# Adding the channel products over four pairs on GpSimd, with fewer sums on TensorE, another load order and a last group in halves

## The chip, the cores and the metric

The kernel runs on the eight cores of one Trainium2 chip. A time is that of the slowest core in microseconds (us), for one execution on the device. Two runs of the kernel before gave 272.38 and 271.97 us, median 272.17 us. The profiled execution, a third one, took 274.48 us, and its slowest core (core 4) spans 272.7 us from its first to its last instruction. The engines are called PE (TensorE, the matrix engine), DVE (VectorE), ACT (ScalarE), POOL (GpSimd) and SP (SyncE, which here only issues DMAs).

## The reference

For x of shape (2, 2048, 2048), read as two entries of 2048 channels by 2048 positions, the reference computes

```
xn  = (x - mean) / sqrt(var + 1e-5)                      # over the positions
q   = transpose(xn, (2, 0, 1))                           # position, entry, channel
p   = softmax(einsum('lnc,lmc->lnm', q, q) / sqrt(2048)) # 2 x 2 per position
s   = xn + transpose(einsum('lnm,lmc->lnc', p, q))
base   = xn @ W_base.T + b_base
weights = sparsemax(xn @ W_router.T + b_router)          # 8 experts
h      = xn @ lora_A (8 experts, rank 16)
out    = x + s * silu(base + sum_e weights_e * h_e @ lora_B_e)
```

With two entries the softmax needs two numbers per position, both sums over all 2048 channels: the sum of e*e and of x0*e, where x0 and x1 are the normalised rows of the two entries and e = x1 - x0.

## The kernel before

Four groups of 512 channels by two halves of the positions give the eight cores. A core owns 512 channels of both entries: 8 tiles of 128 rows, 0 to 7. For these it computes the matrix products. The sums over channels need all 2048 channels, so it also reads the other 24 tiles, and of those only the statistics (both halves of a row) and the products (its own half of the positions) are needed. Tiles 2p and 2p+1 are pair p: the same channels of the two entries. There are 16 pairs, of which 0 to 3 are owned.

A tile is loaded as two transfers of 512 KB, `load_own(t)` (its own half of the positions, a ring of 10 buffers) and `load_rest(t)` (a ring of 5). DVE, or for 7 tiles ACT, makes mean and variance (`stats`, `row_sums`, `row_squares`); POOL turns them into 1/sqrt and shift in a chain of eight or nine tiny instructions (`factors`). Owned tiles are then normalised (tiles 0 and 1 by DVE, the rest by ACT), transposed on PE in four pieces (`transposes`), and split into a high and a low f16 part, `yt_hi` by ACT (`tile_hi`) and `yt_lo` by DVE (`tile_lo`). Weights W come in 8 blocks of two halves (`load_w`), are squared and summed on ACT (`squares`), their sum is totalled on PE (`total`), turned into a power of two on DVE (`block_scale`), and split by ACT (`weights_hi`) and DVE (`weights_lo`). Sixteen groups f of 128 outputs by 512 tokens are computed on PE, each by 48 matmuls of `base(f)` and 3 of `lora(f)`; `gate(f)` on ACT is the silu.

`products(p)` on DVE makes e in the buffer of x1 and x0*e in that of x0; For pairs that are not owned ACT first normalises x0 (`entry0(p)`). `diff_squared(p)` on ACT squares e. `fold(r)` on POOL adds the two results of pair 2r to those of pair 2r+1 (two adds of 128x1024), and `reduce(r)` on PE sums the result over the partitions by a matmul with ones into one bank, `red`, 8 times in all. After the last one `dots` transposes the sums on PE and `weights_of_entries` on DVE makes the two softmax numbers. Only then the end begins: for each f, `put_together` on POOL (yt_hi + yt_lo), `difference`, `half_s` and `times_gate` on DVE, and an addition of x on POOL or DVE (`add_x`), then a store.

The order on each engine is written out by hand as a list of calls, as is SP's list of DMAs. Every engine works its list in order and waits on semaphores; SP too, so that a load whose buffer is not free holds back all loads behind it. A buffer of the own ring comes free when `fold` has read it, for an even pair, or after `reduce`, for an odd one; a buffer of the rest ring after the transposes or the statistics; a W buffer when `weights_lo` has read the half block two before.

Of the kernel before, what the change touches and what calls it, by code (L numbers as in the profile page):

```python
# [15 lines left out]
def build(nc, x_nat, w_t, a_t, r_t, lora_b, bias_t, b_router, x_t, out_t):  # L16
# [26 lines left out]
    Q = 32  # L43
    EPS = 1e-5
# [14 lines left out]
    with ExitStack() as ctx:  # L59
# [3 lines left out]
        def sem(name):  # L63
            return ctx.enter_context(nc.semaphore(name))
# [32 lines left out]
        nmean = sb("nmean", [P, TILES])  # L97
# [6 lines left out]
        nmr = sb("nmr", [P, TILES])  # L104
        off0 = sb("off0", [P, PAIRS])
        EV = 2 + OB
        ssq = sb("ssq", [P, 2 + 3 * OB])
# [34 lines left out]
        s_a = sem("s_a")  # L142
# [89 lines left out]

        def tokens(tb):
            return slice(tb * CH, (tb + 1) * CH)

        def wait_stats(engine, t):
# [3 lines left out]
            if by_act:  # L240
                engine.wait_ge(s_amv, by_act)

# [6 lines left out]
        def _(sp):  # L249
            def load_own(t):  # L250
                before = t - XRING
                if before >= 0:
                    if before // 2 % 2 == 0:
                        sp.wait_ge(s_fold, 2 * (before // 4) + before % 2 + 1)
                    else:
                        sp.wait_ge(s_red, before // 4 + 1)
# [19 lines left out]
            def load_a():  # L276
                sp.dma_start(a_raw, a_t).then_inc(s_a, 16)
                sp.dma_start(r_raw, r_t).then_inc(s_a, 16)
# [9 lines left out]
            def load_xt(f):  # L288
                ob, tb = groups[f]
                if f < FRING:  # L290
                    sp.wait_ge(s_red, PAIRS // 2)
# [4 lines left out]
            def store(f):  # L296
# [3 lines left out]
                else:  # L300
                    sp.wait_ge(s_ov, f - len([k for k in pool_adds if k < f]) + 1)
                sp.dma_start(out_t[ob][:, tokens(tb)], final(f)[1]).then_inc(s_st[f % FRING], 16)
# [8 lines left out]
            load_w(0, 1)  # L311
            load_w(1, 0)
            load_w(1, 1)
            load_own(2)
            load_rest(2)
            load_own(3)
            load_rest(3)
            load_w(2, 0)
            load_vectors()
            load_own(4)  # L320
            load_own(5)
            load_w(2, 1)
            load_rest(4)
            load_rest(5)
            load_rest(6)
            load_b(1)
            load_rest(7)
            load_own(6)
            load_w(3, 0)
            load_own(7)  # L330
            load_rest(8)
            load_own(8)
            load_own(9)
            load_w(3, 1)
            load_rest(9)
            load_own(10)
            load_rest(10)
            load_own(11)
            load_w(4, 0)
            load_own(12)  # L340
            load_w(4, 1)
            load_own(13)
            load_rest(11)
            load_rest(12)
            load_rest(13)
            load_own(14)
# [1131 lines left out]
```

## Time and profile before

| what | value |
|---|---|
| time, median of 2 | 272.17 us (271.97 to 272.38) |
| profiled execution, its time | 274.48 us |
| its span on core 4 | 272.7 us |
| spans of the eight cores | 264.4 to 272.7 us |
| busy: PE, DVE, ACT, POOL | 237.0, 227.4, 163.6, 133.3 us |
| DMA | 52.25 MB, mean 192 GB/s |

The profile page gives busy time by engine, then a table of 40 slices of the span, then groups of instructions by line with the idle time of the engine just before them and what ended that idle time. The timeline of an engine lists its instructions in order of time; a bracket at a row's end is the idle time before it and who ended it. Busy times of PE overlap a little, since ends of matmuls are modelled.

### The profile page before, as it was taken

The page shows a single profiled execution, that of the slowest core. Times are in us where ns is not written, and L with a number is a line of the kernel's source. Part 1 is how long each engine was busy: PE and PEld are TensorE (multiplying, and loading weights), DVE is VectorE, ACT ScalarE, POOL GpSimd, SP SyncE. Part 2 cuts the span into 40 slices and gives each one's busy share as a digit, 9 for nine tenths or more (in the row PEclk, how much of TensorE's full clock was granted, in tenths as well). Part 3 has the DMA queues.
Part 4 walks back from the last instruction along what each step waited for, and adds up shares of the span by engine and source line. Part 5 has one row for each costly group of instructions (what it writes and reads, how often), then busy time and mean ns, then how long its engine had stood idle before and what let it go on. Part 6 is the DMA issues. An engine that isn't in the chain of part 4 may idle for free.

```text
span 272.7 us, 4153 instructions; the slowest of 8 cores (264.4 to 272.7 us)
## 1 busy us (share of the span) xinstructions
PE 237.0 (87%) x1390; PEld 133.7 (49%) x1390; DVE 227.4 (83%) x386; ACT 163.6 (60%) x273; POOL 133.3 (49%) x239
## 2 busy tenths in 40 slices
PE   0056999699997999958999999999988999999992
PEld 0145889499975636423434434443433444444441
DVE  0578797899999968985999378997597999999992
ACT  1379689585897958768996997948574510101101
POOL 2220043237500670781981646689678633894520
PEclk9999999799999999979999999999999999999999
DMA  6999449999549999689899999995001036835352
GB/s 204 254 296 360 142 142 249 267 172 312 171 111 158 274 163 275 195 155 340 252 241 326 153 224 287 172 326 203 2 0 38 0 118 150 287 142 138 96 181 89
DMA packets 17013, 52.25 MB, mean 192 GB/s; under 512 B 2144, under 2 KB 2400, under 8 KB 16864
## 3 DMA queue, kind: packets, MB, share of 16 engines
q1 hardware_dynamic: 16992, 51.99, 69.4%
q8 instruction: 11, 0.18, 0.3%
q14 instruction: 10, 0.08, 0.1%
HBM read 47.78 MB, written 4.19 MB: 191 GB/s over the span
## 4 chain that ended last, share of the span: by engine, by line
PE 41%; DVE 19%; POOL 15%; DMA 9%; DVEq 6%; issue 5%; ACT 4%; SPq 0%; POOLq 0%
PE z L1303 11%; PE z L1304 11%; PE z L1305 11%; DMA xo<-x_nat 6%; POOL xo L483 5%; DVE bn L836 4%; PE tp L1220 4%; DMA xr<-x_nat 3%; DVE yt_lo L894 3%; DVE xo L981 2%; DVEq L980 2%; POOL rsq L458 2%; DVE xo L974 2%; DVEq L838 2%; POOL rsq L462 2%
## 5 line engine op out<-in xcount | busy, mean ns | idle before, releaser
L1303 PE MATMUL z<-yt_hi,w_hi 128*128 128x512 f16 (+1 forms) x288 | 103.4, 359 | 0.2 <-DVE w_lo L884 0.2
L1304 PE MATMUL z<-yt_lo,w_hi 128*128 128x512 f16 (+1 forms) x288 | 103.1, 358 | 0.0
L1305 PE MATMUL z<-yt_hi,w_lo 128*128 128x512 f16 (+1 forms) x288 | 103.0, 358 | 0.0
L483 POOL TENSOR_TENSOR xo<-xo 128x1024 f32<-128x1024 f32 x16 | 38.5, 2427 | 46.4 <-DVE xo L981 23.4
L1303 PEld LDWEIGHTS z<-yt_hi,w_hi 128*128 128x128 f16 x288 | 28.6, 99 | 31.7 <-issue 5.8
L1305 PEld LDWEIGHTS z<-yt_hi,w_lo 128*128 128x128 f16 x288 | 28.4, 99 | 27.6 <-issue 0.6
L662 ACT ACTIVATE g<-z,bias,unscale 128x512 f32<-128x512 f32 x16 | 12.0, 768 | 49.4 <-PE z L1314 49.4
L1304 PEld LDWEIGHTS z<-yt_lo,w_hi 128*128 128x128 f16 x288 | 28.5, 99 | 26.3 <-issue 0.3
L836 DVE BATCH_NORM_STATS2 bn<-xo 128x6 f32<-128x512 f32 x50 | 31.5, 672 | 8.8 <-DMA xo<-x_nat 8.8
L836 DVE BATCH_NORM_STATS2 bn<-xr 128x6 f32<-128x512 f32 x50 | 31.9, 679 | 4.7 <-DMA xr<-x_nat 4.7
L453 POOL TENSOR_SCALAR ve<-mv 128x2 f32<-128x2 f32 (+1 forms) x20 | 7.7, 386 | 48.2 <-DVE mv L839 38.7
L995 DVE SCALAR_TENSOR_TENSOR xo<-xo,hp 128x256 f32<-128x256 f32 x32 | 26.6, 871 | 0.0
L1240 PE MATMUL hb<-a_hl,yt_hi 128*128 128x272 f16 x128 | 25.3, 294 | 0.8 <-DVE scale L855 0.8
L631 ACT ACTIVATE yt_hi<-tp 128x512 f16<-128x512 f32 x32 | 18.1, 592 | 11.8 <-PE tp L1220 11.7
L1242 PE MATMUL hb<-a_hl,yt_lo 128*128 128x136 f16 x128 | 24.6, 232 | 0.0
L1220 PE MATMUL tp<-ident,xo 128*128 128x128 f32 x64 | 10.5, 312 | 15.1 <-DVE xo L875 15.1
L499 POOL TENSOR_TENSOR xo<-xo,xr 128x512 f32<-128x512 f32 x11 | 15.8, 1447 | 15.4 <-DVE xo L1001 10.3
L884 DVE SCALAR_TENSOR_TENSOR w_lo<-w_raw,scale,w_hi 128x1024 f16<-128x1024 f32 (+1 forms) x20 | 23.0, 1163 | 0.0
L493 POOL TENSOR_TENSOR xo<-yt_hi,yt_lo 128x512 f32<-128x512 f16 x16 | 19.9, 1268 | 5.1 <-DMA out_t<-xo 3.9
L652 ACT ACTIVATE xo<-xo 128x1024 f32<-128x1024 f32 x16 | 16.5, 1051 | 9.1 <-DVE xo L981 7.8
L894 DVE TENSOR_TENSOR yt_lo<-tp,yt_hi 128x512 f16<-128x512 f32 x32 | 20.0, 669 | 0.4 <-ACT yt_hi L631 0.4
L647 ACT ACTIVATE xo<-xo,off,rstd 128x1024 f32<-128x1024 f32 x12 | 14.7, 1233 | 9.1 <-POOL off L472 9.1
(116 smaller groups left out, 380.0 us busy)
## 6 DMA issues: line engine op xcount, KB each, us to landing
xo<-x_nat SPq DMA_DIRECT2D x32, 512.0 KB, 10.6
xr<-x_nat SPq DMA_DIRECT2D x32, 512.0 KB, 10.6
w_raw<-w_t SPq DMA_DIRECT2D x16, 512.0 KB, 11.2
xr<-x_t SPq DMA_DIRECT2D x16, 256.0 KB, 4.0
out_t<-xo SPq DMA_DIRECT2D x16, 256.0 KB, 2.7
g<-a_t SPq DMA_DIRECT2D x1, 1024.0 KB, 8.0
b_pre<-lora_b SPq DMA_DIRECT2D x1, 320.0 KB, 10.8
b_pre<-lora_b SPq DMA_DIRECT2D x1, 192.0 KB, 14.0
```

The costliest lines, as they stand in the source:

```text
L483: q.tensor_tensor(second, second, first, ALU.add).then_inc(s_fold, 1)
L493: q.tensor_tensor(final(f)[1], yt_hi[:, ob, tokens(tb)], yt_lo[:, ob, tokens(tb)], ALU.add)\
L836: v.bn_stats(bn[:, slot, c, :], chunks(t, CH)[c])
L884: v.scalar_tensor_tensor(out=w_lo[:, b % WRING, part], in0=w_raw[:, b % RAWRING, part], scalar=one, in1=w_hi[:, b % WRING, part], op0=ALU. ...
L894: v.tensor_tensor(yt_lo[part], tp[i % TPBANKS][:, :].rearrange("p (k r) -> p k r", k=4), yt_hi[part], ALU.subtract).then_inc(s_lo, 1)
L995: v.scalar_tensor_tensor(out=y, in0=d, scalar=hp[:, n * OB + ob:n * OB + ob + 1], in1=y, op0=ALU.mult, op1=ALU.add).then_inc(s_s, 1)
L1220: last = nc.tensor.transpose(tp[i % TPBANKS][:, a * P:(a + 1) * P], chunk, ident[:, :])
L1240: mm(hb[:, 0:2 * AUG], yt_hi[:, k, t * P:(t + 1) * P], a_hl[:, k, :, :].rearrange("p h r -> p (h r)"), start=(k == 0), stop=False)
L1242: last = mm(hb[:, 0:AUG], yt_lo[:, k, t * P:(t + 1) * P], a_hl[:, k, 0, :], start=False, stop=(k == KB - 1))
L1303: mm(out, w_hi[:, w, ks], yt_hi[:, k, cols], start=(k == 0 and half != 1), stop=False)
L1304: mm(out, w_hi[:, w, ks], yt_lo[:, k, cols], start=False, stop=False)
L1305: mm(out, w_lo[:, w, ks], yt_hi[:, k, cols], start=False, stop=False)
```

## The change

`fold(p)` now adds pair p to pair p+1 for three of each four pairs, so the sum of four pairs stands in the last one: 12 folds (24 adds of 128x1024) in place of 8 folds (16 adds), each waiting for the one before it in its four, and `reduce` runs 4 times in place of 8. A buffer of the first three pairs of a four comes free after its fold, one of the fourth after `reduce`.

For tiles that are not owned, `factors` loses one tiny instruction (the mean is no longer negated; DVE's second product instruction subtracts in place of adding).

The load order begins with tile 0, tile 1, then lora_A in two halves (with one semaphore each), then W; before, lora_A stood between tile 0 and tile 1. Tile 2 now stands between the halves of W's blocks, and tile 4 ahead of block 2. The last group of outputs, f = 15, is computed, gated, multiplied, added and stored in two halves of 256 tokens, the second half in another bank. The lists of PE, DVE, ACT, POOL and SP are written in a new order almost throughout. What the work is stays the same in all else.

```diff
-            load_a()
             load_own(1)
             load_rest(1)
+            load_a(0)
+            load_a(1)
             load_w(0, 0)
...
-            def fold(r):
-
-                for n, (ready, count) in enumerate(((s_e, 2 * r + 2), (s_dsq, 2 * r + 2))):
-                    pool.wait_ge(ready, count)
-                    first, second = own_cols(4 * r + n), own_cols(4 * r + 2 + n)
+            def fold(p):
+
+                for n, ready in enumerate((s_e, s_dsq)):
+                    pool.wait_ge(ready, p + 2)
+                    if p % FOLD:
+                        pool.wait_ge(s_fold, folds_before(p) - 1 + n)
+                    first, second = own_cols(2 * p + n), own_cols(2 * p + 2 + n)
                     q.tensor_tensor(second, second, first, ALU.add).then_inc(s_fold, 1)
...
             def reduce(r):
 
+                last_pair = FOLD * (r + 1) - 1
                 for n in range(2):
-                    pe.wait_ge(s_fold, 2 * r + n + 1)
+                    pe.wait_ge(s_fold, folds_before(last_pair) - 1 + n)
...
-            weights_lo(7, 0)
             difference(3)
...
-            base(15, 0, 16)
-            lora(15)
+            base(15, 0, 16, half=0)
+            lora(15, half=0)
+            base(15, 0, 16, half=1)
+            lora(15, half=1)
```

DVE at its start (BN_STATS and BN_AGGR are `stats`, the TENSOR_SCALAR with rstd is `normalise` of a half tile, L894 and L924 are `tile_lo`). Before:

```order
L836 BN_STATS bn<-xo 128x6 x2
L836 BN_STATS bn<-xr 128x6 x2
L839 BN_AGGR mv<-bn 128x2
L875 TENSOR_SCALAR xo<-xo,rstd,nmr 128x1024
L875 TENSOR_SCALAR xr<-xr,rstd,nmr 128x1024
L836 BN_STATS bn<-xo 128x6 x2
```

Now:

```order
L866 BN_STATS bn<-xo 128x6 x2
L866 BN_STATS bn<-xr 128x6 x2
L869 BN_AGGR mv<-bn 128x2
L866 BN_STATS bn<-xo 128x6 x2
L866 BN_STATS bn<-xr 128x6 x2
L869 BN_AGGR mv<-bn 128x2
L905 TENSOR_SCALAR xo<-xo,rstd,nmr 128x1024
```

The statistics of tile 1 moved ahead of the normalisation of tile 0.

DVE in the third four of pairs, around the scale of W's block 5 (the four rows from `tot<-hb` to `scale`); L979 and L981, now L1009 and L1011, are the two instructions of `products`. Before, from the last half of `weights_lo(4)` on:

```order
L882 SCALAR_TENSOR_TENSOR b_lo<-b_pre,scale,b_hi 128x128
L884 SCALAR_TENSOR_TENSOR w_lo<-w_raw,scale,w_hi 128x1024
L848 TENSOR_REDUCE tot<-hb 128x1
L850 TENSOR_SCALAR half_exp<-tot 128x1
L854 TENSOR_SCALAR unscale<-half_exp 128x1
L855 TENSOR_SCALAR scale<-half_exp 128x1
L979 SCALAR_TENSOR_TENSOR xo<-xo,rstd 128x1024
L981 SCALAR_TENSOR_TENSOR xo<-xo,nmr 128x1024
L979 SCALAR_TENSOR_TENSOR xo<-xo,rstd 128x1024
L981 SCALAR_TENSOR_TENSOR xo<-xo,nmr 128x1024
```

Now:

```order
L912 SCALAR_TENSOR_TENSOR b_lo<-b_pre,scale,b_hi 128x128
L914 SCALAR_TENSOR_TENSOR w_lo<-w_raw,scale,w_hi 128x1024
L1009 SCALAR_TENSOR_TENSOR xo<-xo,rstd 128x1024
L1011 SCALAR_TENSOR_TENSOR xo<-xo,mr 128x1024
L866 BN_STATS bn<-xo 128x6 x2
L1009 SCALAR_TENSOR_TENSOR xo<-xo,rstd 128x1024
L1011 SCALAR_TENSOR_TENSOR xo<-xo,mr 128x1024
L878 TENSOR_REDUCE tot<-hb 128x1
L880 TENSOR_SCALAR half_exp<-tot 128x1
L884 TENSOR_SCALAR unscale<-half_exp 128x1
L885 TENSOR_SCALAR scale<-half_exp 128x1
```

Both products and half a tile's statistics moved ahead of the scale, which waits for PE.

POOL at its last four of pairs: the rows of one `factors` call (for pair 15) stand between the folds (L483, now L504). Before:

```order
L483 TENSOR_TENSOR xo<-xo 128x1024 x2
L453 TENSOR_SCALAR ve<-mv 128x2
L454 TENSOR_SCALAR nmean<-mv 128x2
L458 TENSOR_TENSOR rsq<-ve,mhalf 128x2
L460 TENSOR_TENSOR rsq<-rsq 128x2
L462 TENSOR_TENSOR rsq<-rsq,ve 128x2
L464 TENSOR_SCALAR rsq<-rsq 128x2
L466 TENSOR_TENSOR rstd<-rsq 128x2
L468 TENSOR_TENSOR nmr<-nmean,rstd 128x2
L472 TENSOR_TENSOR off<-nmr 128x1
L483 TENSOR_TENSOR xo<-xo 128x1024 x2
```

Now:

```order
L504 TENSOR_TENSOR xo<-xo 128x1024 x2
L472 TENSOR_SCALAR ve<-mv 128x2
L476 TENSOR_TENSOR rsq<-ve,mhalf 128x2
L478 TENSOR_TENSOR rsq<-rsq 128x2
L480 TENSOR_TENSOR rsq<-rsq,ve 128x2
L482 TENSOR_SCALAR rsq<-rsq 128x2
L484 TENSOR_TENSOR rstd<-rsq 128x2
L489 TENSOR_TENSOR mr<-mv,rstd 128x2
L491 TENSOR_TENSOR off<-mr 128x1
L504 TENSOR_TENSOR xo<-xo 128x1024 x4
```

Four adds follow the last factors where two stood.

## Rows read from the trace of the kernel before

**Rows 1.** The page's busy time (share of the span) and instructions, by engine.
```profile
PE 237.0 (87%) x1390; PEld 133.7 (49%) x1390; DVE 227.4 (83%) x386; ACT 163.6 (60%) x273; POOL 133.3 (49%) x239
```

**Rows 2.** Stretches: length, busy us (instructions) of PE, PEld, DVE, ACT, POOL; clock, DMA.
```profile
40.00:55.00 15.00, 12.28 (x98) 10.80 (x97) 12.24 (x22) 11.01 (x19) 5.51 (x17) 0.89 0.97 256
110.00:130.00 20.00, 15.67 (x74) 6.99 (x72) 16.12 (x42) 15.78 (x31) 12.31 (x21) 0.91 0.84 224
190.00:210.00 20.00, 17.70 (x88) 7.51 (x87) 14.35 (x19) 12.29 (x20) 14.04 (x16) 1.00 0.04 14
```

**Rows 3.** Timeline of DVE up to 160 us: start, length, instruction [idle before, its releaser].
```profile
12.01 0.81 DVE L875 TENSOR_SCALAR xo<-xo,rstd,nmr 128x1024 f32<-128x1024 f32 x1 [2.78 <-POOL nmr L468]
...
48.35 1.29 DVE L836 BATCH_NORM_STATS2 bn<-xr 128x6 f32<-128x512 f32 x2 [2.52 <-DMA xr<-x_nat]
...
100.88 1.29 DVE L836 BATCH_NORM_STATS2 bn<-xr 128x6 f32<-128x512 f32 x2 [2.14 <-DMA xr<-x_nat]
...
125.50 0.69 DVE L943 TENSOR_TENSOR hwt_lo<-tp,hwt_hi 128x512 f16<-128x512 f32 x1 [2.66 <-ACT hwt_hi L643]
...
157.70 0.16 DVE L848 TENSOR_REDUCE tot<-hb 128x1 f32<-128x3 f32 x1 [5.23 <-PE hb L1257]
```

**Rows 4.** ACT's first work on lora_A, and SP's issue of three rest halves, tile 4's first.
```profile
11.19 1.91 ACT L563 ACTIVATE junk<-g 128x2048 bf16<-128x2048 f32 x1 [9.19 <-DMA g<-r_t]
...
38.86 2.27 SPq L267 DMA_DIRECT2D xr<-x_nat  x3
```

**Rows 5.** Timelines of POOL (three folds), of DVE beside them, and of ACT (`entry0(15)`).
```profile
155.24 4.67 POOL L483 TENSOR_TENSOR xo<-xo 128x1024 f32<-128x1024 f32 x2
164.99 4.70 POOL L483 TENSOR_TENSOR xo<-xo 128x1024 f32<-128x1024 f32 x2 [5.08 <-DVE xo L981]
...
199.65 5.69 POOL L483 TENSOR_TENSOR xo<-xo 128x1024 f32<-128x1024 f32 x2 [4.03 <-DVE xo L981]
...
158.62 2.38 DVE L979 SCALAR_TENSOR_TENSOR xo<-xo,rstd 128x1024 f32<-128x1024 f32 x1
...
164.83 1.28 DVE L836 BATCH_NORM_STATS2 bn<-xo 128x6 f32<-128x512 f32 x2
...
199.49 1.28 DVE L884 SCALAR_TENSOR_TENSOR w_lo<-w_raw,scale,w_hi 128x1024 f16<-128x1024 f32 x1
200.68 2.45 DVE L882 SCALAR_TENSOR_TENSOR b_lo<-b_pre,scale,b_hi 128x128 f16<-128x128 f32 x1
203.05 3.37 DVE L884 SCALAR_TENSOR_TENSOR w_lo<-w_raw,scale,w_hi 128x1024 f16<-128x1024 f32 x1
...
195.65 1.24 ACT L647 ACTIVATE xo<-xo,off,rstd 128x1024 f32<-128x1024 f32 x1 [3.19 <-POOL off L472]
```

**Rows 6.** Timeline of PE: two sums over channels, and the transposes of `dots`.
```profile
75.84 1.06 PE L1274 MATMUL red<-xo,ones 128*32 128x512 f32 x8
...
205.39 1.05 PE L1274 MATMUL red<-xo,ones 128*32 128x512 f32 x4 [1.31 <-POOL xo L483]
207.68 0.60 PE L1283 MATMUL tp<-ident,haug 128*128 128x128 f32 x4
```

**Rows 7.** Timelines of DVE and ACT at the end: after `dots`, and the last groups.
```profile
208.32 0.17 DVE L948 TENSOR_SCALAR dsb<-tp 128x16 f32<-128x16 f32 x1 [1.31 <-PE tp L1283]
...
221.07 1.27 DVE L884 SCALAR_TENSOR_TENSOR w_lo<-w_raw,scale,w_hi 128x1024 f16<-128x1024 f32 x1
...
265.76 0.69 DVE L1007 TENSOR_TENSOR xo<-xo,xr 128x512 f32<-128x512 f32 x1
268.78 0.69 DVE L1001 SCALAR_TENSOR_TENSOR xo<-xo,g 128x512 f32<-128x512 f32 x1 [2.32 <-ACT g L662]
269.50 0.69 DVE L1007 TENSOR_TENSOR xo<-xo,xr 128x512 f32<-128x512 f32 x1
...
256.88 0.78 ACT L662 ACTIVATE g<-z,bias,unscale 128x512 f32<-128x512 f32 x1 [10.23 <-PE z L1314]
267.89 0.78 ACT L662 ACTIVATE g<-z,bias,unscale 128x512 f32<-128x512 f32 x1 [10.23 <-PE z L1314]
```

More of the change, by code:

```diff
@@ L43, in build @@
     Q = 32
+    FOLD = 4
     EPS = 1e-5
@@ L141, in build @@
         s_xr = [sem(f"s_xr{k}") for k in range(RESTRING)]
-        s_a = sem("s_a")
+        s_a = [sem(f"s_a{j}") for j in range(2)]
+        s_r = sem("s_r")
         s_w = [[sem(f"s_w{k}_{h}") for h in range(2)] for k in range(RAWRING)]
@@ L241, in wait_stats, with folds_before @@
                 engine.wait_ge(s_amv, by_act)
+        def folds_before(p):
+            return 2 * len([k for k in range(p) if k % FOLD != FOLD - 1])
         def rstd_count(t):
@@ L294, in load_xt, with store @@
                 sp.dma_start(final(f)[0], x_t[ob][:, tokens(tb)]).then_inc(s_xt[f % FRING], 16)
-            def store(f):
+            def store(f, half=None):
                 ob, tb = groups[f]
@@ L407, in _ @@
             store(7)
+            store(8)
+            load_xt(9)
+            load_xt(10)
+            load_xt(11)
             load_xt(12)
-            store(8)
             load_xt(13)
+            load_xt(14)
+            load_xt(15)
             store(9)
@@ L520, in _ @@
             pair_factors(11)
-            fold(4)
-            fold(5)
+            fold(8)
+            fold(9)
+            fold(10)
             pair_factors(12)
@@ L653, in diff_squared, with gate @@
                     .then_inc(s_dsq, 1)
-            def gate(f):
+            def gate(f, half=None):
                 ob, tb = groups[f]
@@ L820, in _ @@
             gate(14)
-            gate(15)
+            gate(15, 0)
+            gate(15, 1)
         @block.vector
@@ L980, in products @@
                     dve.drain()
-                    v.scalar_tensor_tensor(out=x0, in0=x0, scalar=nmr[:, one], in1=x1, op0=ALU.add, op1=ALU.mult)\
+                    v.scalar_tensor_tensor(out=x0, in0=x0, scalar=mr[:, one], in1=x1, op0=ALU.subtract, op1=ALU.mult)\
                         .then_inc(s_e, 1)
@@ L1081, in _ @@
             tile_lo(7, 0)
-            products(2)
             products(3)
+            stats(8, 1)
             stats(9, 0)
+            weights_lo(2, 1)
+            tile_lo(7, 1)
             stats(9, 1)
             stats(11, 0)
-            tile_lo(7, 1)
-            tile_lo(7, 2)
             stats(11, 1)
@@ L1171, in _ @@
             half_s(7)
+            weights_lo(7, 1)
             difference(8)
@@ L1292, in base @@
                 cols = slice(tiles[0] * P, (tiles[-1] + 1) * P)
-                out = z[f % ZBANKS][:, cols.start - tb * CH:cols.stop - tb * CH]
+                out = z_bank(f, half)[:, cols.start - tb * CH:cols.stop - tb * CH]
                 if first == 0 and f >= ZBANKS:
@@ L1320, in _ @@
             transposes(0, 2)
+            transposes(0, 3)
             total_aug()
[L1322 removed]
             transposes(1, 0)
             transposes(1, 1)
+            total(0)
             transposes(1, 2)
[L1326 removed]
+            transposes(1, 3)
+            base(0, 0, 6, half=0)
+            total(1)
+            base(0, 6, 10, half=0)
             hidden(0)
[L1328 to L1333 removed]
+            base(0, 10, 12, half=0)
             transposes(2, 0)
             transposes(2, 1)
+            base(0, 12, 14, half=0)
             transposes(2, 2)
[L1337 removed]
+            hidden(1)
+            base(0, 14, 16, half=0)
+            base(1, 0, 10, half=0)
             transposes(2, 3)
```

471 lines of the change are left out of this document (239 added, 232 removed).

## The prediction

> **What bounds the kernel now.** I read the busy times first: PE is busy for 87% of the span and DVE for 83%, so neither alone explains 272.7 us [rows 1]. Then the stretches, the waits of DVE, and the timelines of DVE, POOL and PE around the one point that cuts the program in two: the transposes of the channel sums (`dots`). Before it all statistics, products and folds must be done; after it stands a fixed end.
>
> `dots` runs on PE at 207.68, and DVE goes on at 208.32 [rows 6, 7]. What sets that moment is not PE: at the last sum over channels it waits for POOL's fold [rows 6], and it idles for 2.3 of the 20 us around it [rows 2]. POOL waits for DVE's products [rows 5]. So the chain that sets `dots` is DVE's: statistics, products, folds.
>
> After `dots`, DVE works without a stop from 208.32 to 266.45 (58.1 us), then waits 2.32 us for the last gate; two instructions later, at 270.19, it is done, and the store ends the span 2.5 us after that [rows 7]. PE needs 11.01 us for each of the last five groups (267.89 less 256.88) [rows 7]. The two run nearly level there. The time is thus the time of `dots` plus some 60 us, and the question is how far `dots` moves.
>
> **The change, part by part.** All shifts are of DVE's start after `dots`, 208.32 before.
>
> *Fewer sums on PE.* One sum takes 1.06 us [rows 6]; four less give PE 4.2 us. But PE waits at the last sum, so this only makes its wait longer: nothing by itself. Against it, the last sum and `dots` now come after all of base(10), 18 matmuls later; at 11.01 us for the 51 of a group that is 3.9 us. With its 2.3 us of waiting gone PE could reach `dots` at 207.7 - 2.3 - 4.2 + 3.9 = 205.1, earlier by what it sheds of earlier waits: 2.7 us in 40 to 55 (12.28 busy of 15) and 4.3 us in 110 to 130 (15.67 of 20) [rows 2]. The forecast below needs it at 203.3, so 1.8 us of these 7.0; I take them as shed, since DVE is who it waited for in both, and DVE comes earlier.
>
> *The loads at the start.* DVE idled 2.78 us at 12.01 for POOL's factors of tile 0 [rows 3]. The statistics of tile 1 now stand there, and tile 1 takes the place in the queue of lora_A, which had landed when ACT began on it at 11.19 [rows 4]. They fill the gap, at the price that the normalisation of tile 0 starts after them: 11.2 plus 1.28 for two statistics and a small aggregation, some 12.9 in place of 12.0. PE's first transposes move by 0.9 us, but those of tile 1 come earlier. DVE's wait of 2.52 us at 48.35 was for tile 4's second half, issued at 38.86 behind a half of W block 2 that waited for `weights_lo` [rows 3, 4]; in the new list products(0) stands ahead of it as work. I take both as gone: -5.3 us. The ends are +0.9 (only the delay is left) and -5.3.
>
> *The middle.* The wait of 2.66 us at 125.5 goes, since two half tiles of statistics now stand before that instruction, and the wait for the load of 2.14 us at 100.88 stays [rows 3]: -2.7 us. A buffer of pairs 1, 5, 9 and 13 now comes free one pair later, and one half of W block 4 stands ahead of tile 9 on SP, waiting for `weights_lo(2)`; SP holds back all loads behind it. The ends are +2.1 (the load wait once more) and -4.8 (both gone).
>
> *The scale of block 5.* DVE's longest wait before `dots` is 5.23 us at 157.70 for PE's total [rows 3]. Two products (four instructions of 1.28 us) and half a tile's statistics (1.28) now stand ahead of it, 6.4 us of work. -5.2 us; the ends are 0 and -5.2.
>
> *The added folds.* Eight more adds of 2.43 us on POOL do not by themselves lengthen a chain, but they can hold DVE. Beside the fold at 164.99 DVE's statistics took their usual 1.28 us. Beside the one at 199.65 three instructions with two inputs took 1.28, 2.45 and 3.37 us; the first and the last are the same form, so the last lost 2.1 us to the add that it met, and that is the price that I take per add. The instruction at 158.62 took 2.38 in place of 1.28: 1.1 us [rows 5]. In the first two fours the new folds stand beside statistics. In the third, folds 8, 9 and 10 (six adds) stand beside products(10), products(11) and three pieces of `weights_lo`, with statistics between. I let three of the six be met: 6.3 less the 1.1 lost there now, +5.2 us. The ends are -1.1 (none) and +11.5 (all six).
>
> Two rules of the Trainium skill bear on this. SBUF — State Buffer, section Who interferes with whom, says that a VectorE instruction with two SBUF inputs and a GpSimd instruction that reads SBUF exclude each other, and the later one waits for the whole of the other. By that rule an add met could cost up to 2.43 in place of 2.1, and my sum would be 1.0 us higher. GPSIMD Engine Reference, section Engine selection, sends an elementwise add to VectorE, as GpSimd is about twice as slow with two inputs. By that rule eight adds at half of 2.43, an estimate, would add 9.7 us to DVE, against 8.8 that I charge here and in the next term: a sum of 265.1, about the same.
>
> *The last four.* Before, one fold followed products(15). Now POOL begins fold(13) right after its last factors, while ACT needs 1.24 us for entry0(15) [rows 5]; the first instruction of products(15) then meets the rest of an add (1.2), the second a whole one (2.4), and fold(14) starts so much later. +3.6 us; the ends are 0 and +4.9 (two adds).
>
> Sum: -5.3 - 2.7 - 5.2 + 5.2 + 3.6 = -4.4, so DVE goes on at 203.9.
>
> *The end.* Half of `weights_lo(7)` (1.27 us at 221.07) moves ahead of `dots` [rows 7], where DVE now waits anyway, so DVE needs 58.1 - 1.3 = 56.8 us and is ready for the last product at 260.7. PE, at `dots` at 203.3, needs about 0.5 for it, three matmuls (0.6) and five groups (55.0): 259.4, and the silu of the last half some 0.4 (half of 0.78). So DVE no longer waits there, and the wait of 2.32 is gone. The halves then help little: they would shorten what follows the last gate, and that is no longer last. Four half instructions cost about what two whole ones do (1.41), an extra 0 to 0.3. In all the end gives -3.6.
>
> From the span of 272.7: -4.4 - 3.6 = -8.0, so 264.7 in a profiled execution like this one. That one took 274.48, 2.3 above the median; I take the shift off the median: 272.17 - 8.0 = **264.2 us**.
>
> **The rivals.**
> - *The adds hold DVE* (slower). The blocking seen at 200.68 and 203.05 happens in every four. All six adds of the third met (+6.3 on my sum), both of the last (+1.3) and four in the first two (8.4): 264.2 + 16.0 = 280.2. For: the loss is there wherever two inputs met an add [rows 5]. Against: DVE's list has statistics right behind most products, and beside these the fold at 164.99 cost nothing [rows 5]. It decides from four more adds met than I charge, 8.0 / 2.1. Chance 0.11.
> - *The start gives nothing.* DVE's waits there are filled by earlier work, but the same loads, scales and transposes end it: -5.3 becomes 0, the time 269.5. For: the DMA engines were already busy for most of the stretch from 40 to 55 (0.97) [rows 2]. Against: the order of loads did change, and tile 1 is 1 MB earlier. With other terms missed by half the case covers 267 to 272. Chance 0.26.
> - *PE is all that is left.* If no add meets DVE, `dots` would be at 194 for DVE, and PE sets it, at 205.1 - 7.0 = 198.1. That is 5.2 ahead of the 203.3, the time 259. For: PE's waits are all on DVE. Chance 0.12.
> - My forecast, 260 to 266.7: 0.51.
>
> The range is 258 to 272: it reaches the PE case below and the empty start above, and leaves out the held DVE, the deepest part of the PE case and little else, about 0.16. A change of 2% (5.4 us) is about what can be told from none: faster than 266.7 with 0.60, between 266.7 and 277.6 with 0.33, slower with 0.07.
>
> **What would show it.** In the profile after: no wait of DVE above 2 us near its normalisation of tile 0 and at tile 4 (the start); the scale of block 5 without a wait (the third four); products(10), products(11) and `weights_lo` beside folds at 2 to 3.5 us in place of 1.28 for about three of them; PE waiting for POOL at its last sum; DVE's first instruction after `dots` near 204; no wait of DVE for the last gate. I am wrong if DVE waits for loads in the middle more than before, if PE's clock falls in a long wait for the last sum (40 to 55 shows a mean of 0.89 around 2.7 us of idling [rows 2]), or if the products of the first two fours are also slowed.

## The result, and the profile after

The changed kernel takes 271.34 us (median), the kernel before 273.37 beside it: a ratio of 0.9939, 95% interval 0.9916 to 0.9963. By the ratio it is faster by 1.7 us where 8.0 were forecast, and so within 2% where over 2% was given 0.60. The profiled execution took 270.54 us, the span of its slowest core (core 0) is 268.7 us. In some runs below, two cores or one die (four cores) ran slower throughout, whatever the kernel; there only the other, undisturbed cores are compared.

The page of the changed kernel, busy time and instructions by engine, which answers [rows 1]:

```profile
PE 233.3 (87%) x1413; PEld 136.7 (51%) x1413; DVE 233.8 (87%) x388; ACT 163.4 (61%) x276; POOL 160.0 (60%) x235
```

POOL has 26.7 us more. DVE has 6.4 us more (8.1 on the mean of the eight cores) with nearly the same instructions: that is the price of the added adds. The stretches of [rows 2], now (length, busy us of PE, PEld, DVE, ACT, POOL; clock, DMA), and one more:

```profile
40.00:55.00 15.00, 14.51 (x138) 12.82 (x137) 14.54 (x30) 12.31 (x21) 6.11 (x21) 1.00 0.91 241
110.00:130.00 20.00, 18.68 (x95) 8.70 (x97) 18.64 (x47) 16.42 (x31) 12.46 (x14) 1.00 0.93 246
190.00:210.00 20.00, 15.21 (x63) 6.19 (x61) 13.86 (x19) 11.58 (x16) 14.98 (x9) 0.83 0.04 13
...
198.00:204.00 6.00, 6.00 (x16) 2.17 (x17) 5.05 (x8) 5.31 (x7) 4.24 (x2) 0.51 0.00 0
```

In the first two PE and DVE are now nearly full: most of what PE idled there is shed, as the forecast needed. Around `dots` PE is busy for less than before, and from 198 to 204 it works at a granted clock of 0.51, near the lower of its levels (1.2 GHz). The timeline of PE says why:

```profile
192.46 0.38 PE L1344 MATMUL z<-yt_hi,w_lo 128*128 128x512 f16 x1
197.62 0.56 PE L1295 MATMUL hb<-ssq,ones 128*128 128x3 f32 x2 [4.79 <-DVE scale L885]
...
204.90 1.07 PE L1313 MATMUL red<-xo,ones 128*32 128x512 f32 x8
...
207.20 0.60 PE L1322 MATMUL tp<-ident,haug 128*128 128x128 f32 x4
```

PE waits 4.79 us for the scale of W's block 6, which the change moved on DVE behind products(15): the total for block 7 goes into the bank from which that scale is read. Then 14 matmuls run 0.43 us apart in place of 0.22, four more follow, and only then the last sum, 2.3 us after the fold has ended (199.68 plus 2.92, below). Timelines of POOL and DVE in the third four and the last four (L1009 and L1011 are `products`, L912 and L914 `weights_lo`, L504 the adds), and of DVE behind `dots`:

```profile
150.17 16.93 POOL L504 TENSOR_TENSOR xo<-xo 128x1024 f32<-128x1024 f32 x6
...
151.53 2.08 DVE L1009 SCALAR_TENSOR_TENSOR xo<-xo,rstd 128x1024 f32<-128x1024 f32 x1 [1.16 <-ACT xo L674]
153.68 3.22 DVE L1011 SCALAR_TENSOR_TENSOR xo<-xo,mr 128x1024 f32<-128x1024 f32 x1
156.82 0.15 DVE L878 TENSOR_REDUCE tot<-hb 128x1 f32<-128x3 f32 x1
...
164.81 3.36 DVE L914 SCALAR_TENSOR_TENSOR w_lo<-w_raw,scale,w_hi 128x1024 f16<-128x1024 f32 x1
...
190.17 5.63 POOL L504 TENSOR_TENSOR xo<-xo 128x1024 f32<-128x1024 f32 x2
196.97 2.35 POOL L504 TENSOR_TENSOR xo<-xo 128x1024 f32<-128x1024 f32 x1 [1.16 <-DVE xo L1011]
199.68 2.92 POOL L504 TENSOR_TENSOR xo<-xo 128x1024 f32<-128x1024 f32 x1 [0.37 <-ACT xo L679]
...
191.53 2.08 DVE L1009 SCALAR_TENSOR_TENSOR xo<-xo,rstd 128x1024 f32<-128x1024 f32 x1 [3.53 <-ACT xo L674]
193.68 3.21 DVE L1011 SCALAR_TENSOR_TENSOR xo<-xo,mr 128x1024 f32<-128x1024 f32 x1
...
207.84 0.17 DVE L978 TENSOR_SCALAR dsb<-tp 128x16 f32<-128x16 f32 x1 [2.69 <-PE tp L1322]
...
264.84 0.74 DVE L1033 SCALAR_TENSOR_TENSOR xo<-xo,g 128x256 f32<-128x256 f32 x2
```

The scale of block 5 (156.82) has no wait any more. The five instructions with two inputs shown here take 2.08 to 3.36 us beside adds, in place of 1.28. DVE goes on at 207.84 (before, on core 4, 208.32 [rows 7]), and at the end it does not wait for the last gate.

One core is not enough to compare the stages, as the slowest core is another one in each run. The next table has, from DVE's timelines of all eight cores, the mean time at which DVE ends an instruction (for `dots`, begins the first one behind it):

| DVE at | before | after | shift | forecast |
|---|---|---|---|---|
| end of products(1) | 61.3 | 57.6 | -3.7 | -5.3 |
| end of products(9) | 146.1 | 143.2 | -2.9 | -8.0 |
| end of the last statistics | 184.9 | 182.4 | -2.5 | -8.0 |
| end of products(15) | 195.0 | 194.6 | -0.4 | |
| first instruction behind `dots` | 204.0 | 205.3 | +1.3 | -4.4 |
| span | 268.3 | 266.2 | -2.1 | -8.0 |

The row at 48.35 in [rows 3], DVE's wait for tile 4's second half, was core 4's. The same instruction before, on cores 0 and 1:

```profile
48.64 1.28 DVE L836 BATCH_NORM_STATS2 bn<-xr 128x6 f32<-128x512 f32 x2 [0.61 <-DMA xr<-x_nat]
...
46.11 1.28 DVE L836 BATCH_NORM_STATS2 bn<-xr 128x6 f32<-128x512 f32 x2
```

### The profile page after: what moved, and what is told of

The parts are those of the page before. It is cut to its first block, busy times and chain, and to the rows that moved or that the text cites. A ratio compares the mean times of both kernels' runs of the same rounds, so it can differ in the third digit from the quotient of the medians.

```text
span 268.7 us, 4223 instructions; the slowest of 8 cores (263.9 to 268.7 us)
## 1 busy us (share of the span) xinstructions
PE 233.3 (87%) x1413; PEld 136.7 (51%) x1413; DVE 233.8 (87%) x388; ACT 163.4 (61%) x276; POOL 160.0 (60%) x235
## 4 chain that ended last, share of the span: by engine, by line
DVE 44%; DMA 20%; issue 11%; PE 7%; POOL 7%; DVEq 6%; ACT 3%; SPq 0%; POOLq 0%
DMA xr<-x_nat 10%; DMA xo<-x_nat 10%; DVE bn L866 9%; DVE xo L1025 8%; DVE w_lo L914 5%; DVE yt_lo L924 4%; POOL xo L504 3%; DVEq L868 3%; DVE xo L1017 3%; DVE xo L1004 2%; PE z L1342 2%; PE z L1343 1%; PE tp L1256 1%; PE z L1344 1%; DVE xo L1002 1%
## 5 line engine op out<-in xcount | busy, mean ns | idle before, releaser
L504 POOL TENSOR_TENSOR xo<-xo 128x1024 f32<-128x1024 f32 x24 | 61.0, 2561 | 23.8 <-DVE xo L1004 11.5
L690 ACT ACTIVATE g<-z,bias,unscale 128x512 f32<-128x512 f32 (+1 forms) x16 | 11.9, 756 | 42.0 <-PE z L1354 42.0
L520 POOL TENSOR_TENSOR xo<-xo,xr 128x512 f32<-128x512 f32 x11 | 16.8, 1545 | 13.8 <-DMA xr<-x_t 8.0
L914 DVE SCALAR_TENSOR_TENSOR w_lo<-w_raw,scale,w_hi 128x1024 f16<-128x1024 f32 (+1 forms) x20 | 24.9, 1262 | 0.0
L1025 DVE SCALAR_TENSOR_TENSOR xo<-xo,hp 128x256 f32<-128x256 f32 x32 | 24.6, 806 | 0.0
L1276 PE MATMUL hb<-a_hl,yt_hi 128*128 128x272 f16 x128 | 23.4, 279 | 1.1 <-DVE yt_lo L924 1.1
L1278 PE MATMUL hb<-a_hl,yt_lo 128*128 128x136 f16 x128 | 22.8, 223 | 0.0
L924 DVE TENSOR_TENSOR yt_lo<-tp,yt_hi 128x512 f16<-128x512 f32 x32 | 20.7, 675 | 1.5 <-ACT yt_hi L658 1.5
L618 ACT ACTIVATE w_hi<-w_raw,scale 128x1024 f16<-128x1024 f32 (+1 forms) x20 | 18.9, 968 | 4.4 <-DVE scale L885 4.4
L1009 DVE SCALAR_TENSOR_TENSOR xo<-xo,rstd 128x1024 f32<-128x1024 f32 x12 | 17.1, 1422 | 4.8 <-ACT xo L674 4.7
```

The source lines that it names most:

```text
L504: q.tensor_tensor(second, second, first, ALU.add).then_inc(s_fold, 1)
L618: a(w_hi[:, b % WRING, part], w_raw[:, b % RAWRING, part], ACT.Copy, scale=scale[:, 2 + b:3 + b])\
L914: v.scalar_tensor_tensor(out=w_lo[:, b % WRING, part], in0=w_raw[:, b % RAWRING, part], scalar=one, in1=w_hi[:, b % WRING, part], op0=ALU. ...
L924: v.tensor_tensor(yt_lo[part], tp[i % TPBANKS][:, :].rearrange("p (k r) -> p k r", k=4), yt_hi[part], ALU.subtract).then_inc(s_lo, 1)
L1025: v.scalar_tensor_tensor(out=y, in0=d, scalar=hp[:, n * OB + ob:n * OB + ob + 1], in1=y, op0=ALU.mult, op1=ALU.add).then_inc(s_s, 1)
L1276: mm(hb[:, 0:2 * AUG], yt_hi[:, k, t * P:(t + 1) * P], a_hl[:, k, :, :].rearrange("p h r -> p (h r)"), start=(k == 0), stop=False)
```

## The experiments

The kernels below ran in four sets, each beside the kernel before. As a measure the changed kernel ran again beside three of them: at 0.9922 (0.9885 to 0.996), without a ratio, and at 0.9896 (0.9848 to 0.9943) of the kernel before. The diffs are shortened, and are against the changed kernel unless another is named.

> 

> The changed kernel itself, unaltered, as the measure for the kernels that run beside it: 0.994 of the kernel before (0.992 to 0.996 measured). All theories expect DVE's first instruction after `dots` near 207.8 us on the slowest core, with PE waiting some 4.8 us for the scale of W's block 6 at its second last total.

> 

> The changed kernel itself once more, as the measure for the three kernels beside it, since the runs beside the last three were on another chip, where one die was slower throughout. Expected: 0.992 to 0.994 of the kernel before, `dots` at DVE 205 to 206 (mean over the cores).

> 

> The changed kernel once more, as the measure for the three kernels beside it: 0.992 to 0.994 of the kernel before; the last statistics end at 182 to 184 (mean over undisturbed cores), `dots` at 205 to 206.

**First set: PE's wait, or the adds?** The scale alone:

```diff
             products(14)
+            block_scale(6)
             products(15)
-            block_scale(6)
```

> 

> Only the scale of W's block 6 is moved on DVE, from behind products(15) to between products(14) and products(15), where DVE idles 3.5 us in the changed kernel. Theory A (the new wait of PE for this scale, and the half clock behind it, hold the last sum and `dots`): PE's wait of 4.8 us at the second last total goes; the last sum starts when POOL's fold ends (202.6) in place of 204.9, and DVE goes on after `dots` 0.9 to 2.3 us earlier, the smaller figure if PE then waits for the fold itself and comes out of that at the lower clock: 0.4 to 0.9% faster than the changed kernel. Rival B (the chain of products and folds alone sets `dots`): DVE's start after `dots` and the time stay within 0.3 us. Rival C (loads set the chain, and all is shifted by them): the same as B.

Measured 0.9926 (0.989 to 0.9961), the same as the changed kernel. PE's wait for the scale is gone, and two others stand in its place (timeline of PE, core 1, then a stretch with the columns of [rows 2]):

```profile
199.63 1.91 PE L1313 MATMUL red<-xo,ones 128*32 128x512 f32 x4 [2.11 <-POOL xo L504]
202.92 1.92 PE L1313 MATMUL red<-xo,ones 128*32 128x512 f32 x4 [1.37 <-POOL xo L504]
```

```profile
199.00:205.00 6.00, 4.00 (x9) 0.50 (x10) 6.00 (x4) 3.06 (x5) 3.94 (x3) 0.56 0.00 0
```

PE now waits for the fold and comes out of that at the low clock: DVE goes on behind `dots` 10.8 us after products(15), in the changed kernel beside it 10.3 (means over the cores). The first wait had only hidden these. With work for PE ahead of the sum as well:

```diff
-            base(10, 8, 14)
-            reduce(3)
-            base(10, 14, 16)
+            base(10, 8, 16)
+            lora(10)
+            base(11, 0, 6)
+            reduce(3)
+            base(11, 6, 8)
             dots()
-            lora(10)
-            base(11, 0, 16)
+            base(11, 8, 16)
```

> 

> The scale of block 6 as in the run before, and PE's list is changed: the rest of base(10), lora(10) and 18 matmuls of base(11) stand ahead of the last sum, six matmuls behind it, then `dots`. Theory A: PE has work at full clock until about the time the fold ends; the last sum starts at 202.6, `dots` at 204.6, and DVE goes on 2.6 us earlier than in the changed kernel (205.2), 1.0% faster than it. Rival B: the same time as the changed kernel. A third way: PE reaches the sum later than the fold ends, since it has 51 matmuls of 0.2155 us to do from 192.5 (203.5), and the gain is 1.7 us.

Measured 0.9908 (0.9872 to 0.9944). PE no longer waits near `dots`, which follows products(15) by 9.1 us in place of 10.3, so 1.2 of the 2.6 us that theory A gave are there; but in the time no gain can be told. Then fewer adds, by the old sums over two pairs (the folds and sums in the lists follow):

```diff
-    FOLD = 4
+    FOLD = 2
```

> 

> The changed kernel with sums over two pairs as before (8 folds, 16 adds on POOL, 8 sums on PE), everything else in its new order. Theory A (the adds hold DVE's instructions with two inputs: some 5.9 us in the third four of pairs, some 2.7 us at products(15)): products(15) ends 5 us earlier, so that the scale of block 6 and PE's total come earlier too, and DVE goes on after `dots` 4 to 6 us earlier: 1.5 to 2.2% faster than the changed kernel. Rival B (the added adds stand beside statistics and cost nothing; the new waits are all on PE): products(15) within 1 us, and PE, with four sums more (4.2 us), is level or up to 1% slower than the changed kernel. Rival C (loads set the chain): the folds' end moves by less than 1 us, same time.

Measured 0.9981 (0.9942 to 1.002). By its number this is rival B: 0.6% slower than the changed kernel, products(15) within 1 us. Its mechanism is not B's. Products(14) and (15) took 5.7 in place of 8.3 us, as A expects. But products(10) and (11) took 7.9 us, as in the changed kernel, since four adds still stand at products(11) and the low parts behind it, and DVE waited 5.6 us for loads ahead of its last statistics. I put that down to the sum of pairs 8 and 9, which frees a buffer and which I had placed late on PE. The mean span is level (265.9 against 266.0); the time is that of the slowest core, and in the profile its wait for these loads was 9.5 us.

**Second set, cores 4 to 7.** The same with that sum earlier:

> 

> Sums over two pairs once more, with one sum (pairs 8 and 9) moved up on PE by ten slices of base(7), so that the load whose buffer it frees is issued at 157 in place of 165: in the run before DVE waited 5.6 us for loads ahead of its last statistics (0.25 in the changed kernel). Theory A (adds hold DVE): the last statistics end 1.5 to 2 us earlier than in the changed kernel, products(15) 4.5 us earlier, `dots` 3 to 4.5 us earlier, 1 to 1.6% faster. Rival B: no gain in the products; PE's four more sums make it level or slower. Rival C (the sum's place on PE is not what holds the loads): DVE's waits for loads stay at 5 us, and the time is that of the run before.

On these cores DVE waited 1.3 us for loads ahead of its last statistics, and products(14) and (15) took 5.8 us. But `dots` came 12.2 us behind products(15): PE, without a wait of its own there, came late to its total for block 7, and DVE waited 4.9 us for it and 2.2 for `dots`. Mean span of cores 4 to 7: 264.1 against 268.1 of the kernel before and 265.1 of the next kernel; the changed kernel was not beside it, so this does not decide between A and its rivals. The last group whole again (DVE's list; the others follow):

```diff
-            times_gate(15, 0)
-            times_gate(15, 1)
-            add_x(15, 0)
-            add_x(15, 1)
+            times_gate(15)
+            add_x(15)
```

> 

> The changed kernel with the last group of outputs whole again (matmuls, gate, product, addition and store undivided), all else as changed. The reading of the prediction (the halves help little, since DVE no longer waits for the last gate: 263.65 plus 0.56 against DVE's 264.84 in the changed kernel): DVE still has no wait there, the time stays within 0.5 us of the changed kernel. Rival (the end's gain of 3.5 us is the halves'): DVE waits 1 to 2.5 us for the last gate, 0.4 to 0.9% slower than the changed kernel.

> 

> The last group of outputs whole again, once more. If the halves help little (the prediction's reading): within 0.5 us of the changed kernel. If the end's gain is theirs: 1 to 2.5 us slower than it, with a wait of DVE for the last gate. The first run of it leaves a third possibility: faster by about 1 us, since four half instructions on DVE and two on ACT cost more than whole ones and DVE ends last.

The first run has no changed kernel beside it. The second gave 0.992 (0.9865 to 0.9974); undisturbed cores had a mean span of 266.0 (standard error 0.2) against 265.4 (0.3) of the changed kernel beside it. Timelines of DVE and ACT, core 0:

```profile
264.30 0.68 DVE L1039 TENSOR_TENSOR xo<-xo,xr 128x512 f32<-128x512 f32 x1
264.90 0.68 DVE L1031 SCALAR_TENSOR_TENSOR xo<-xo,g 128x512 f32<-128x512 f32 x1
...
263.53 0.78 ACT L689 ACTIVATE g<-z,bias,unscale 128x512 f32<-128x512 f32 x1 [10.23 <-PE z L1350]
```

The gate ends at 264.31 and DVE comes to it at 264.90, without a wait: the halves are worth under a microsecond, if anything. The load order alone, undone:

```diff
-            load_own(1)
-            load_rest(1)
             load_a(0)
             load_a(1)
+            load_own(1)
+            load_rest(1)
```

> 

> The changed kernel with lora_A (both halves) again loaded between tile 0 and tile 1; nothing else is moved. If the new load order makes the start's gain: products(1) end 3.5 to 5 us later than in the changed kernel (61 to 63 in place of 57.6, the mean over the cores), and the kernel is 1.3 to 1.8% slower than the changed one. If the gain at the start comes from DVE's and PE's new lists (statistics of tile 1 ahead of the normalisation of tile 0): products(1) end within 1 us, and the time is the same. If loads in the middle swallow a delay at the start: products(1) later, but `dots` within 1 us.

> 

> lora_A loaded ahead of tile 1, once more. In the first run products(1) ended at 60.9 in place of 56.8 (mean over the cores) with 4 us more of waiting for loads, and the delay was still there at `dots`. Expected from it: 3.5 to 5 us slower than the changed kernel (1.3 to 1.9%), level with or slower than the kernel before, so that the load order alone carries more than the whole change gains. The rival (the delay is caught up, as DVE then waits less at the middle's loads): under 1 us.

In the first run cores 4 to 7 had a mean span of 269.4 against 268.1 of the kernel before. In the second, products(1) ended at 61.2 against 57.4, all cores, and the mean span of undisturbed cores was 269.2 (0.2) against 265.4 (0.3); the ratio to the kernel before is 1.0023 (0.9981 to 1.0065). Timeline of DVE, core 2:

```profile
10.26 0.26 DVE L869 BATCH_NORM_AGGREGATE mv<-bn 128x2 f32<-128x24 f32 x1
15.80 1.29 DVE L866 BATCH_NORM_STATS2 bn<-xo 128x6 f32<-128x512 f32 x2 [5.28 <-DMA xo<-x_nat]
```

Tile 1 is waited for: 4.7 us on the mean core, 0.8 in the changed kernel beside it. The 3.8 us stay to the end. So under the new lists the load order is worth more than the whole gain, and with the old load order the rest of the change leaves the kernel where it was. What the new load order is worth under the old lists was not run; the new list of DVE, which puts tile 1's statistics ahead of the normalisation of tile 0, needs tile 1 early.

**Sums on PE where the adds are exposed.** First the last four (cores 4 to 7 compared): POOL keeps fold(12), PE sums pairs 13, 14 and 15 by themselves.

```diff
-    FOLD = 4
+    FOLDED = [0, 1, 2, 4, 5, 6, 8, 9, 10, 12]
...
-            fold(13)
-            fold(14)
...
-            base(10, 0, 8)
-            total(7)
-            base(10, 8, 14)
             reduce(3)
-            base(10, 14, 16)
+            base(10, 0, 6)
+            reduce(4)
+            base(10, 6, 8)
+            total(7)
+            base(10, 8, 12)
+            reduce(5)
+            base(10, 12, 14)
             dots()
+            base(10, 14, 16)
```

> 

> The changed kernel with other sums at the end: POOL folds pair 12 into 13 only, and PE sums pairs 13, 14 and 15 each by itself (6 sums over channels in place of 4, 20 adds in place of 24), so no add stands between products(15) and the last sum; the scale of block 6 stands between products(14) and products(15), ACT copies the sums and does the exponentials ahead of the high parts of block 7, and DVE does half of the low part of block 7 after `dots`. Theory A (adds at the end of the chain and PE's late sum hold `dots`): products(15) take 2.6 us in place of 5.3, the last sum follows some 2 us later, and DVE goes on after `dots` 6 to 8 us earlier than in the changed kernel (mean 197 to 199 in place of 205.3); with the end as long as now 2.2 to 2.7% faster than the changed kernel. Rival B (PE is level with DVE at the end, and has two sums more, 2.1 us): `dots` as early, but DVE waits for the last gate 2 to 3 us: 1.0 to 1.8% faster. Rival C (what `dots` gains is given back behind it, since DVE's two-input work there meets POOL's): the end is 4 us longer, under 1% faster.

Mean span 263.9, the kernel before 268.1, with the whole last group 265.1. Products(15) were short (2.6 us), but `dots` still came 10 us behind them, for PE reached its sums late, and DVE waited for a total (core 4):

```profile
196.50 0.16 DVE L878 TENSOR_REDUCE tot<-hb 128x1 f32<-128x3 f32 x1 [4.94 <-PE hb L1295]
...
199.00 1.07 PE L1316 MATMUL red<-xo,ones 128*32 128x512 f32 x8
```

So I moved the sums and `dots` up in PE's list, and what waits for totals behind `dots` (against the kernel just shown; DVE's and ACT's lists change too, as the expectation says):

```diff
             reduce(3)
-            base(10, 0, 6)
+            base(10, 0, 2)
             reduce(4)
-            base(10, 6, 8)
-            total(7)
-            base(10, 8, 12)
+            base(10, 2, 8)
             reduce(5)
-            base(10, 12, 14)
+            base(10, 8, 10)
             dots()
-            base(10, 14, 16)
+            total(7)
+            base(10, 10, 16)
```

> 

> As the run in which PE sums pairs 13, 14 and 15 by itself, but PE's three last sums and `dots` stand earlier in its list (behind 2, 8 and 10 slices of base(10)), its total for block 7 behind `dots`, the scale of block 6 behind products(15), the scale of block 7 and half of the low part of block 6 behind DVE's work on the two softmax numbers; on ACT the square of pair 15 and the copy of the sums stand ahead of parts of the weights. In the run before it DVE waited 5 us for PE's total between products(15) and the scale, and PE reached the last sum 7 us behind products(15). Theory A (once no add and no total stands in the chain, `dots` follows products(15) by 4 to 5 us; PE then loses nothing by waiting): DVE goes on at 198 to 200 in place of 205.3, and the time is 4.5 to 6 us under the changed kernel's (ratio 0.970 to 0.976 to the kernel before). Rival B (PE, never idle from 60 us on, is level with DVE): DVE goes on at 198 to 200 but waits 2 to 4 us for the last gate; 2 to 4 us under the changed kernel (0.978 to 0.986). Rival C: DVE's start after `dots` is not earlier by more than 2 us, for a wait that is not seen yet.

> 

> The kernel with PE's three last sums and `dots` early in its list, once more, for an interval: the first time it ran, one execution was undisturbed, 264.95 us, and undisturbed cores had a mean span of 260.8 against 265.4 of the changed kernel and 267.4 of the kernel before. Expected: 0.970 to 0.978 of the kernel before, and 4 to 5 us under the changed kernel.

Measured in the second run: 0.9772 (0.9716 to 0.9829), 3.4 us under the changed kernel beside it (266.98 against 270.41), less than the 4 to 5 expected; the first had undisturbed cores at 260.8 against 265.4. Timelines of DVE and PE, then a stretch, core 7:

```profile
193.22 1.28 DVE L1011 SCALAR_TENSOR_TENSOR xo<-xo,mr 128x1024 f32<-128x1024 f32 x1
198.97 0.17 DVE L978 TENSOR_SCALAR dsb<-tp 128x16 f32<-128x16 f32 x1 [1.01 <-PE tp L1325]
...
196.03 1.07 PE L1316 MATMUL red<-xo,ones 128*32 128x512 f32 x8
198.33 0.60 PE L1325 MATMUL tp<-ident,haug 128*128 128x128 f32 x4
```

```profile
190.00:210.00 20.00, 20.00 (x104) 8.55 (x102) 14.32 (x27) 10.72 (x16) 9.93 (x11) 1.00 0.04 13
```

`dots` now follows products(15) by 4.3 us, and DVE goes on at 196.6 (mean), 8.2 us earlier than beside it. In this stretch PE never waits and keeps its clock. Of the 8.2, some 3.8 us are work that I moved behind `dots` (half of the low part of block 6, half of block 7's, a scale); the mean span gains 4.1 and the time 3.4. DVE does not wait for the last gate, so rival B does not explain the rest. Fewer adds and the new place of the sums came together here: fewer adds alone had left PE late.

The third four alone, with the changed kernel's end:

```diff
-    FOLD = 4
+    FOLDED = [0, 1, 2, 4, 5, 6, 10, 12, 13, 14]
...
-            base(6, 0, 16)
+            base(6, 0, 10)
+            reduce(2)
+            reduce(3)
+            base(6, 10, 16)
```

> 

> The changed kernel, only in the third four of pairs with fewer adds on POOL: pairs 8 and 9 are each summed by PE as they are (in the middle of base(6)), POOL folds only pair 10 into 11; 6 sums and 20 adds in all. The last four, with its three folds, is unchanged. If the six adds in a row hold DVE (the prediction's price, 5.2 to 6.3 us): products(10) and (11) take 5.2 in place of 7.9 us, the low parts of block 5 3 to 4.5 in place of 6.6, and the last statistics end 4 to 5 us earlier (177 to 179); `dots` 3 to 4.5 us earlier, 1.1 to 1.6% faster than the changed kernel. If loads set the last statistics by then: products as above, but 2 us or more of new waits for loads, and under 0.7% faster. If the price were only in the profile and not on the path: the same last statistics within 1 us.

Measured 0.9806 (0.9758 to 0.9855). Products(10) and (11) took 5.1 in place of 7.9 us, the low parts of block 5 3.8 in place of 6.4: 5.3 us of DVE's time for four adds. The last statistics end 2.9 us earlier (179.1), as waits for loads (1.4 more) and for ACT and PE (0.9) took part of it. `dots` came 4.2 us earlier: PE, with two sums more to do, waits 0.7 us for the scale of block 6 in place of 4.4 (means), and 1.2 us are gained there. The time is 2.4 us (0.9%) under the changed kernel's, between the adds' 1.1 to 1.6% and the loads' 0.7%: the adds are on the path, and loads take back a part. Timeline of DVE, core 4, the slowest:

```profile
151.20 1.28 DVE L1009 SCALAR_TENSOR_TENSOR xo<-xo,rstd 128x1024 f32<-128x1024 f32 x1 [1.03 <-ACT xo L674]
152.56 1.29 DVE L1011 SCALAR_TENSOR_TENSOR xo<-xo,mr 128x1024 f32<-128x1024 f32 x1
...
158.61 1.28 DVE L866 BATCH_NORM_STATS2 bn<-xo 128x6 f32<-128x512 f32 x2 [2.54 <-DMA xo<-x_nat]
```

Both, the kernel with early sums and a third four without adds beside products(10) and (11) (against the kernel with early sums; the sums as in the diff above):

```diff
-    FOLDED = [0, 1, 2, 4, 5, 6, 8, 9, 10, 12]
+    FOLDED = [0, 1, 2, 4, 5, 6, 10, 12]
```

> 

> The last run's kernel with the third four summed as in the second run of this set: 8 sums on PE as before the change, 8 folds, none of them beside products(8) to (11) but one, none behind products(15). If DVE sets the end: 2 to 4 us under the run before it (0.957 to 0.968 of the kernel before). If PE does (it was 1.4 us ahead of DVE at the last gate, and gets 2.1 us more work): DVE waits for the last gate, and the time is level with the run before it, within 1 us. If loads do: waits for loads grow by 2 us or more, and the time is level.

Measured **0.9695 (0.9648 to 0.9742), 265.23 us**: faster than both kernels, 5.2 us under the changed one, with as many sums on PE (8) and adds on POOL (16) as before the change. Against the early sums alone (266.98) it is 1.8 us, between the 2 to 4 of DVE and the 1 of PE. It is not as much as both gains together, since DVE and PE are level at the end: DVE goes on behind `dots` at 196.2, hardly earlier than with the early sums alone (196.6), as it now waits there 3.7 us for PE in place of 0.8 (means); and on the slowest core the last gate ends at 258.37, when DVE has come to its two last products at 258.03.

## Why the prediction was wrong, step by step

The sum had two sides: DVE was to wait 13.2 us less before `dots` (start 5.3, middle 2.7, scale 5.2) and to lose 8.8 to the adds. Adding up DVE's waits on all cores up to its first instruction behind `dots`, the mean falls from 30.2 to 21.9 us, so 8.2 less; and `dots` came 1.3 later, so DVE was busy 9.5 us longer. **The step that failed is the first side, the waits that go: 8.2 us in place of 13.2. The price of the adds was right.** Of the waits, 3.4 us went at the start, 1.6 in the middle, 4.7 ahead of the last statistics, and 1.5 came back behind these. Of the 9.5, 1.3 us are the half of the low part of block 7 that now stands ahead of `dots`, as the prediction has it; so the adds took 8.2 us against 8.8. The measured 271.34 lies within the range of 258 to 272, but at its edge and by luck: `dots` missed its place by 5.7 us.

- *The start*, -5.3. DVE's waits up to products(1) fell by 3.4 us (14.2 to 10.8). The wait of 2.78 for POOL's factors is gone on every core. But the one of 2.52 at 48.35 [rows 3] was that of core 4: the mean over the cores was 0.6, and four cores had none. I took a row of the slowest core for the rule of all. What else moved evens out: DVE waits 1.4 us more for ACT's high part of the first tiles and 1.7 less for PE's totals. The rival that the start gives nothing (269.5, in a case of 267 to 272) has the measured time in its case, but not its condition: 3.4 us did come, and undoing the load order costs 3.8.
- *The middle*, -2.7. The wait for ACT is gone as forecast (2.66 to 0.05). The waits for loads, which I let stand, rose from 0.8 to 2.3 us: a part of what I gave as the other end of the bounds ("the load wait once more"), and I named it under what would make me wrong. Which of the two reasons named there made the loads later was not tested. A half low part of W (1.3 us) also moved here from the third four, so that products(9) gained less than products(1).
- *The scale of block 5*, -5.2: -4.7 up to the last statistics. Its own wait is gone; 1.25 us for ACT stand in its place.
- *The added folds*, +5.2: the products and low parts of that stretch took 6.4 us more on the mean core, inside the bounds of -1.1 to 11.5. Taking four of the six adds away gave 5.3 back, and 2.4 us of time: the term is on the path. The rule of the Trainium skill that I weighed there (SBUF — State Buffer, Who interferes with whom: two-input VectorE work and GpSimd reads exclude each other) put the term 1.0 higher, at 6.2, and that was the nearer figure. The first two fours, whose adds stand beside statistics, lost 0.3 us.
- *The last four*, +3.6: products(15) and (14) took 3.5 us more, and DVE's first instruction behind `dots` moved 3.8 later against the last statistics. The size is right, its make-up is not, so it is right by luck: 2.1 us come up to the end of products(15), 1.7 behind it, from the late sum of PE. Where PE's waits were taken away, 1.2 of these 1.7 went.
- *PE*, nothing by itself: missed in its mechanism. I had PE wait for the fold; in fact it waits for DVE's scale of block 6, works on at the low clock and reaches the sum 2.3 us late. I had listed a falling clock, not this wait, though the kernel showed the scale behind products(15) in DVE's list. Its price is small alone, as the fold's end stands right behind it: removing it gave nothing.
- *The end*, -3.6: the span ends 60.9 us after `dots` on the mean core in place of 64.4, -3.5, with no wait for the last gate (2.1 before, mean) and no help that shows from the halves. The other 1.3 I had put on the half low part that left; the low parts behind `dots` took no less, while `half_s` took 3.0 us less and the other instructions of the last groups some 2 more. That part is luck.

Of the rivals, "the adds hold DVE" was half right: they hold it where I had priced them, and not in the first two fours. "PE is all that is left" did not come here; in two kernels of the second set, in which no add meets products(15), PE did set `dots` (DVE waits 4.7 and 4.9 us for its total), and in the last one PE and DVE are level. The Trainium skill, GPSIMD Engine Reference, Engine selection, sends elementwise adds to VectorE and not to GpSimd. No run here puts them on VectorE. Those with fewer adds on POOL and sums on TensorE gave 0.9806 with 20 adds and 0.9695 with 16, against 0.9896 with 24; but 16 adds by the old pairs gave 0.9981. It is the place of the adds that counted, and not their number alone.

## What to carry to other kernels

A wait read on the slowest core is that core's: take the mean over all cores before it goes into a sum. Work moved to a free engine is not free where its instructions hold up those of the engine that bounds; here it cost nothing beside statistics, which have one input, and 0.8 to 2.1 us per instruction beside those with two. Where the chain is exposed, let TensorE sum directly, and place the sum where TensorE comes to it in time. Before a wait is priced, ask which wait stands right behind it: the one that is removed may only have hidden the next.

## What the runs showed of the hardware

The blocking goes both ways, and a tiny instruction can pay for a whole big one. Timelines of POOL and DVE in the changed kernel, at products(12) and (13):

```profile
175.09 0.20 POOL L480 TENSOR_TENSOR rsq<-rsq,ve 128x2 f32<-128x2 f32 x1
175.37 1.06 POOL L482 TENSOR_SCALAR rsq<-rsq 128x2 f32<-128x2 f32 x1
176.51 1.28 POOL L484 TENSOR_TENSOR rstd<-rsq 128x2 f32<-128x2 f32 x1
177.86 1.12 POOL L489 TENSOR_TENSOR mr<-mv,rstd 128x2 f32<-128x2 f32 x1
179.06 1.28 POOL L491 TENSOR_TENSOR off<-mr 128x1 f32<-128x1 f32 x1
...
176.45 1.28 DVE L1011 SCALAR_TENSOR_TENSOR xo<-xo,mr 128x1024 f32<-128x1024 f32 x1
177.65 1.28 DVE L1009 SCALAR_TENSOR_TENSOR xo<-xo,rstd 128x1024 f32<-128x1024 f32 x1
```

These POOL instructions, on one or two numbers per partition, take 0.19 to 0.20 us alone, as the first one here does, and 1.06 to 1.28 beside DVE's of 1.28.

And a wait of PE costs more than its own length: behind 4.79 us of idling 14 matmuls took 5.9 us (198.04 to 203.94, granted clock near 0.5) in place of 3.0.
